# Filling an attention stack by 32 transfers inside SBUF instead of through a copy in DRAM

### What does this kernel compute?

```python
qkv = x @ W_attn
q1 = qkv[..., 0 * C:1 * C].reshape(B, T, H, hd)
k1 = qkv[..., 1 * C:2 * C].reshape(B, T, H, hd)
q2 = qkv[..., 2 * C:3 * C].reshape(B, T, H, hd)
k2 = qkv[..., 3 * C:4 * C].reshape(B, T, H, hd)
v = qkv[..., 4 * C:6 * C].reshape(B, T, H, 2 * hd)
attn1 = jnp.einsum('bthd,bshd->bhts', q1, k1) * scale
attn2 = jnp.einsum('bthd,bshd->bhts', q2, k2) * scale
score = jax.nn.softmax(attn1 - lam * attn2, axis=-1)
out = jnp.einsum('bhts,bshd->bthd', score, v)
out = (1.0 - LAMBDA_INIT) * out.reshape(B, T, E)
return out @ W_proj
```

### What does the change do?

The DRAM tensor is gone. `halves` is laid out in another way, as 1536 columns to a unit: low keys, high queries, high keys, low queries; so two of the three row blocks of the stack are each one run of 768 columns in the source. Units are worked in pairs: for each pair 4 transfers for the high keys of row block 0 are issued once both units' high keys are made, and 12 more once all four products are split. Each transfer takes one head place of two units, 32 partitions to 32 partitions. The order of the products of units 2 and 3 becomes keys, keys, queries, queries. The scores of a unit wait for all 16 transfers of its pair.

```diff
-    order += [("product_b", 0, 1), ("product_b", 1, 1), ("product_b", 0, 0), ("send_b", 0), ("product_b", 1, 0),
-              ("send_b", 1), ("stack_b", 0)]
-    for n in range(2, UNITS):
-        order += [("product_b", n, 1), ("product_b", n, 0), ("send_b", n), ("stack_b", n - 1)]
-    order += [("stack_b", UNITS - 1), ("own_rows",), ("first_split",)]
+    for pair in range(UNITS // 2):
+        order += [("product_b", n, 1) for n in (2 * pair, 2 * pair + 1)] + [("stack_keys", pair)]
+        order += [("product_b", n, 0) for n in (2 * pair, 2 * pair + 1)] + [("stack_b", pair)]
+    order += [("own_rows",), ("first_split",)]
...
-    halves = sb(mem, "qk_halves", [P, UNITS, 2, WIDE], F32R)
+    halves = sb(mem, "qk_halves", [P, UNITS, 2 * WIDE], F32R)
     HIGH, LOW = 0, 1
+    part_at = {(1, LOW): slice(0, S), (0, HIGH): slice(S, WIDE), (1, HIGH): slice(WIDE, WIDE + S),
+               (0, LOW): slice(WIDE + S, 2 * WIDE)}
...
-            pe.wait_ge(stacked[n], 16 * 5)
+            pe.wait_ge(stacked[n // 2], 16 * 4 * HU)
...
-        if kind == "send_b":
-
-            n, = at
-            sp.wait_ge(lo_made, max(nth["product_b", n, 1], nth["product_b", n, 0]))
-            nc.sync.dma_start(qk_sent[n], halves[:, n, :, :].bitcast(F32)).then_inc(sent[n], 16)
-        elif kind == "stack_b":
-
-            n, = at
-            sp.wait_ge(sent[n], 16)
-            source = qk_sent[n].rearrange("(g p) h s -> h p g s", g=HU)
-            for r, half, columns in ((0, HIGH, slice(0, WIDE)), (1, HIGH, k_part), (1, LOW, q_part),
-                                     (2, LOW, k_part), (2, HIGH, q_part)):
-                nc.sync.dma_start(stack[32 * r:32 * r + 32, n, :, columns].bitcast(F32),
-                                  source[half, :, :, columns]).then_inc(stacked[n], 16)
+        if kind in ("stack_keys", "stack_b"):
+
+            pair, = at
+            units = slice(2 * pair, 2 * pair + 2)
+            if kind == "stack_keys":
+                sp.wait_ge(hi_made, max(nth["product_b", n, 1] for n in (2 * pair, 2 * pair + 1)))
+                moves = ((0, k_part, slice(WIDE, WIDE + S)),)
+            else:
+                sp.wait_ge(lo_made, max(nth["product_b", n, 0] for n in (2 * pair, 2 * pair + 1)))
+                moves = ((1, slice(0, WIDE), slice(WIDE, 2 * WIDE)), (2, slice(0, WIDE), slice(0, WIDE)),
+                         (0, q_part, slice(S, WIDE)))
+            for r, columns, source in moves:
+                for g in range(HU):
+                    nc.sync.dma_start(stack[32 * r:32 * r + 32, units, g, columns].bitcast(F32),
+                                      halves[32 * g:32 * g + 32, units, source].bitcast(F32)).then_inc(stacked[pair], 16)
```

More of the change, by code:

```diff
@@ L1672, in attention_b @@
     k_part, q_part = slice(0, S), slice(S, WIDE)
-    sent = [signal(f"b_sent_{n}") for n in range(UNITS)]
-    stacked = [signal(f"b_stacked_{n}") for n in range(UNITS)]
+    stacked = [signal(f"b_stacked_{pair}") for pair in range(UNITS // 2)]
     placed = [signal(f"b_placed_{n}") for n in range(UNITS)]
@@ L1688, in attention_b @@
     max_t = sb(mem, "max_t_b", [HU, 2, OWN], F32R)
-    qk_sent = nc.dram_tensor("qk_sent", (UNITS, P, 2, WIDE), F32).ap()
     sides = [step for step in order if step[0] in ("values_b", "product_b")]
@@ L1824, in vector @@
             scale = 1.0 if is_key else q_scale[:, 0:1]
-            columns, width = (k_part, S) if is_key else (q_part, OWN)
+            width = S if is_key else OWN
             dve.wait_ge(q_scale_made, 1)
             dve.wait_ge(hi_made, nth[step])
-            nc.vector.scalar_tensor_tensor(halves[:, n, LOW, columns], ps[:, side_bank[step], 0:width], scale,
-                                           halves[:, n, HIGH, columns].bitcast(F32), ALU.mult,
+            nc.vector.scalar_tensor_tensor(halves[:, n, part_at[is_key, LOW]], ps[:, side_bank[step], 0:width], scale,
+                                           halves[:, n, part_at[is_key, HIGH]].bitcast(F32), ALU.mult,
                                            ALU.subtract).then_inc(lo_made, 1)
@@ L1876, in scalar @@
             act.wait_ge(products_done, nth[step])
-            columns, width = (k_part, S) if is_key else (q_part, OWN)
-            nc.scalar.activation(halves[:, n, HIGH, columns], ps[:, side_bank[step], 0:width], ACT.Copy,
+            width = S if is_key else OWN
+            nc.scalar.activation(halves[:, n, part_at[is_key, HIGH]], ps[:, side_bank[step], 0:width], ACT.Copy,
                                  scale=1.0 if is_key else q_scale[:, 0:1]).then_inc(hi_made, 1)
```

### What did one profiled run look like?

How to read it: one execution, slowest core, us unless ns; L and a number is a source line. 1 busy time by engine, 2 the same in 40 slices (tenths; PEclk the granted TensorE clock), 3 DMA queues, 4 the chain that set the end, 5 groups by cost and what they waited for, 6 DMA issues and landing times.

```text
span 742.6 us, 11119 instructions; the slowest of 8 cores (738.4 to 742.6 us)
## 1 busy us (share of the span) xinstructions
PE 694.5 (94%) x4348; PEld 396.6 (53%) x4360; DVE 470.1 (63%) x887; ACT 425.9 (57%) x687; POOL 162.4 (22%) x110
## 2 busy tenths in 40 slices
PE   2699999999999998899999899999998996998998
PEld 1244343433333343445453368888886554548997
DVE  4768769988997995876773365443445353546333
ACT  1378888888888881366776544433332224644552
POOL 2000000000005006986000024432220310006551
PEclk9799999999999999999999999999999997999999
DMA  4014000000000000000000075223321492029400
GB/s 103 0 32 140 1 1 2 1 1 1 1 2 1 1 2 1 0 1 2 2 1 1 1 245 207 87 86 100 113 86 43 111 264 51 1 77 321 156 1 30
DMA packets 12486, 42.30 MB, mean 57 GB/s; under 512 B 3233, under 2 KB 4273, under 8 KB 11922
## 3 DMA queue, kind: packets, MB, share of 16 engines
q1 hardware_dynamic: 11858, 41.03, 18.2%
q10 hardware_dynamic: 576, 0.56, 0.4%
HBM read 37.05 MB, written 3.67 MB: 55 GB/s over the span
## 4 chain that ended last, share of the span: by engine, by line
PE 84%; DVE 8%; DMA 4%; ACT 2%; issue 1%; SPq 0%; POOL 0%; DVEq 0%; ACTq 0%
PE ps L679 20%; PE ps L1430 17%; PE ps L1440 8%; PE ps L694 7%; PE ps L1137 4%; PE ps L1102 4%; PE ps L1080 4%; PE ps L672 4%; PE ps L1730 3%; PE ps L201 2%; PE ps L1786 2%; DMA qk_sent<-qk_halves 1%; PE ps L1771 1%; DVE pair_in L801 1%; DMA stack<-max_t_b 1%
## 5 line engine op out<-in xcount | busy, mean ns | idle before, releaser
L801 DVE TENSOR_SCALAR pair_in<-key_words,row_words 128x512 f32<-128x512 f32 x448 | 184.9, 489 | 19.5 <-PE ps L679 18.7
L885 ACT ACTIVATE pair_mid<-ps,row_bias 128x512 f32<-128x512 f32 x224 | 147.8, 688 | 33.7 <-PE ps L679 29.1
L679 PE MATMUL ps<-pair_in,w_hi 128*64 128x512 f16 x896 | 146.1, 391 | 2.9 <-DVE pair_in L801 2.9
L1169 DVE TENSOR_REDUCE maxes<-ps 128x2 f32<-128x1024 f32 x64 | 75.0, 1220 | 34.2 <-PE ps L1080 34.2
L679 PEld LDWEIGHTS ps<-pair_in,w_hi 128*64 128x64 f16 x896 | 51.0, 109 | 77.3 <-issue 16.3
L679 PE MATMUL ps<-pair_in,w_lo 128*64 128x512 f16 x448 | 88.5, 390 | 0.0
L1212 ACT ACTIVATE ex<-ps 128x512 f32<-128x512 f32 x112 | 61.2, 595 | 28.5 <-PE ps L1102 27.5
L1528 POOL TENSOR_TENSOR ffn_up_lo<-ffn_raw,ffn_up_hi 128x1024 fp32r<-128x1024 f32 x18 | 44.2, 2455 | 127.6 <-ACT ffn_up_hi L1502 127.6
L1481 DVE TENSOR_TENSOR ffn_down_lo<-ffn_raw,ffn_down_hi 128x512 fp32r<-128x512 f32 x32 | 47.4, 1483 | 26.8 <-ACT ffn_down_hi L1507 26.8
L694 PE MATMUL ps<-pair_mid,w_slide 128*32 128x512 f32 x512 | 61.6, 598 | 0.0
L1470 DVE TENSOR_TENSOR ffn_inner<-ffn_silu,ps 128x512 f32<-128x512 f32 (+1 forms) x32 | 17.7, 554 | 63.6 <-PE ps L1430 61.1
(11 more groups left out here) (249 smaller groups left out, 1175.6 us busy)
## 6 DMA issues: line engine op xcount, KB each, us to landing
ffn_raw<-in_w_ffn SPq DMA_DIRECT2D x32, 768.0 KB, 5.3
qk_sent<-qk_halves SPq DMA_DIRECT2D x4, 768.0 KB, 7.2
wb_qk<-in_wb_qk SPq DMA_DIRECT2D x1, 2048.0 KB, 13.3
stack<-qk_sent SPq DMA_DIRECT2D x8, 256.0 KB, 9.2
stack<-qk_sent SPq DMA_DIRECT2D x4, 384.0 KB, 7.9
lam_in<-in_lambdas SPq DMA_DIRECT2D x1, 1024.0 KB, 6.1
wb_v<-in_wb_v SPq DMA_DIRECT2D x1, 1024.0 KB, 15.6
wb_proj<-in_wb_proj SPq DMA_DIRECT2D x1, 1024.0 KB, 18.1
```

The costliest lines, as they stand in the source:

```text
L679: s = nc.tensor.matmul(ps[F2 * half:F2 * half + F2, bank + which, :], w_part[:, :], words.rearrange("p (s two) -> p s two", two=2)[:, :, o ...
L801: s = nc.vector.tensor_scalar(p.pair_in[:, (4 * n + i) % N_PAIR, :], p.key_words[:, :], p.row_words[:, row:row + 1], None, ALU.min)
L885: nc.scalar.activation(p.pair_mid[:, n % NG, which, :], ps[:, bank + which, :], ACT.Relu, bias=bias).then_inc(p.mid_made, 1)
L1169: nc.vector.tensor_reduce(maxes[:, 2 * pair:2 * pair + 2, n], ps[:, 2 * pair:2 * pair + 2, :], AX.X, ALU.max).then_inc(maxes_made, 1)
```

### How long did it take before?

| | |
|---|---|
| time, of two runs the one without a disturbed die | 744.12 us |
| profiled execution, its own time | 743.79 us |
| its span, slowest core (core 2) | 742.6 us |
| spans of the 8 cores | 738.4 to 742.6 us |
| TensorE busy in the span | 694.5 us (94%) |
| VectorE, ScalarE, GpSimd busy | 63%, 57%, 22% |
| second attention, products to projection | about 574 to 660 us |
| transfers `qk_sent<-qk_halves` | 4, of 768 KB |
| transfers `stack<-qk_sent` | 20, of 128, 256 or 384 KB |

### What was expected?

TensorE was taken to bound the kernel where the change acts. 5.3 us of waiting and 2.7 us of lost clock, together 8.0 us, were to bring 744.1 us to 736 us, between 731 and 743 us.

### Did it help?

Change in run time: -0.71%.

| | before | after |
|---|---|---|
| time, median | 743.98 us | 738.88 us |
| ratio, 95% interval | | 0.9929 (0.9914 to 0.9944) |
| span of the profiled execution, slowest core (core 2 in both) | 742.6 us | 738.2 us |
| spans of the 8 cores | 738.4 to 742.6 us | 733.3 to 738.2 us |

The kernel became faster by 0.7%, inside the forecast range.

A forecast was written before the change was run, and what follows sets the result against it.

The forecast's parts named there:

- the forecast wait of 5.3 us: TensorE's wait at the first exponent scores for the transfer putting the turned maxima into the stack; 5.3 us, predicted to vanish.
- the round trip: Stack filling: the copy into DRAM, 3.1 MB, and the fetches waiting on it; removing it should empty the queues before the maxima.
- the issue behind ten stack transfers: Before the exponent scores: maxima ready by 608.8 us, their transfer issued at 610.07 us, behind the last ten stack transfers.
- the 11.11 us that these had waited for the copy: Stack filling: the last ten stack transfers in the queue had waited 11.11 us for the copy in DRAM.
- the traffic: Before the exponent scores: the maxima's transfer lands 8.53 us after its issue, among the stack transfers' traffic.
- The 3 us estimated for the transfer on idle engines: Maxima's transfer after the change: issued at 608.8 us, 3 us to land, there before TensorE finishes other work at 613.4 us.
- 2.7 us of lost clock: TensorE's clock in the 8 us from 616 us: 3.2 us lost through idle time, of which 2.7 us come back.
- 0.5 us under VectorE's maxima: Exponent scores: the part of the 3.2 us of lost clock not counted as gain, since it hides under VectorE's maxima.
- The stack's end: Stack filling: 4.6 MB take 14.4 to 22 us from 583 us, ending before 606 us, with queues empty for the maxima.
- The feared slowing: Stack filling: 32-partition transfers at half rate, 150 GB/s, first pair 3 to 4 us late, kernel 748 us; no separate chance given.

### Why was the prediction right in direction and range, and 3 us too large?

The measured outcome is 738.88 us against 743.98 us before, ratio 0.9929; forecast were 736 us, between 731 and 743 us.

**The cause of the gain: 3.1 MB of copies no longer keep the DMA engines busy when the maxima's transfer needs them.** The forecast said that this small transfer lands late among the stack's traffic, and that without the copy it would find free engines. That was right. On the slowest core the first exponent score came 37.0 us after the first query product before and 31.5 us after; the forecast wait of 5.3 us vanished. In the kernel before with the fetches' wait for their own copies taken away (they read unit 0's) the ratio was 1.0001; with three of the four copies left out as well it was 0.9953, and the change itself on the same chip had 0.9956. So the bytes did it, and neither the direct transfers nor the new order of products were needed for it. Put back into the new kernel as transfers that nobody reads, the copies took 1.7 of the about 3 us that the average core had gained, and on the four cores with an undisturbed clock the first exponent score came at 33.7 to 33.9 us instead of 31.4 to 31.5. The ratio of the slowest cores mostly hid this (0.9963); in that run's trace no core's clock fell afterwards. With all the bytes the new kernel is still a little ahead of the old one; its earlier first transfers may be why, which was not tried.

**What the forecast mixed in: the queue and the round trip.** It named three obstacles, the issue behind ten stack transfers, the 11.11 us that these had waited for the copy, and the traffic. The reading itself was off: only the last five of the ten depended on that copy, and SyncE never waited longer than 4.8 us for one. With that wait taken away the last of them was issued about 4 us earlier and the time did not move (ratio 1.0001). With the maxima's transfer issued from ScalarE's queue it took 6.67 us all the same on one core; the waits on the eight cores were 0.2 to 3.4 us instead of 2.5 to 6.2 us, on another chip, and the time did not move either (ratio 0.9994, up to 0.26% of gain not excluded). In the kernel before, three cores (3, 4 and 6) issued that transfer as soon as ScalarE had the maxima, and TensorE still waited 2.5 to 3.8 us. So the traffic is the main part; a share for the order in the queue is not ruled out. The 3 us estimated for the transfer on idle engines was not measured; after the change it was in place within 4.5 us (issued at 609.75, scores at 614.2 us without a wait).

**The step that failed: 2.7 us of lost clock would come back.** The forecast took the idle time before the first exponent score as the only cause of the low clock after it, and reckoned that clock back whole but for 0.5 us under VectorE's maxima. On the slowest core nothing came back: first to last exponent score took 35.1 us before and 35.2 us after. The pieces can be read from cores without them. Where neither the new wait nor a drop is present, these scores take 32.4 us (two cores of the run in which ScalarE issued the maxima's transfer), so 35.1 - 32.4 = 2.7 us was indeed the price of the low clock before. After the change TensorE meets VectorE's maxima of unit 1, which until then had been finished under the long wait: 1.4 us idle, 33.7 - 32.4 = 1.3 us of the scores. On three of eight cores the clock then fell to its lower level again (0.65 on average in 616 to 619 us on the slowest), which costs 35.2 - 33.7 = 1.5 us. The 1.3 and 1.5 us together take the 2.7 us away.

With those maxima turned one step later the wait shrank, no core dropped, and the ratio was 0.9931 against 0.9956 for the change on the same chip. The intervals overlap, so that the 1.9 us are not proven for the slowest core; averaged over all eight cores the span was 737.3 against 738.3 us. The times of the change itself fit too. In three of its twelve executions no core's mean clock over the span was under 0.988, and these took 736.5 us, close to the forecast 736; in the other nine at least one core stood at 0.986, and they took 738.6 to 740.2 us. Where in the kernel the clock fell in those is known for the profiled one alone.

**The stack's end was forecast too early, without harm.** It was put before 606 us, at 213 to 320 GB/s. The fill ran at 195 to 227 GB/s with the engines full, the last transfer was issued at 606.5 us and the engines fell idle before 609 us. ScalarE had the maxima at 609.8 us, so 1 us of margin remained, and the scores wanted them at 614.2 us.

**The feared slowing did not come.** Transfers from 32 partitions to 32 partitions were priced at 150 GB/s at worst, which would have made the first pair late. They ran at about the same 195 to 227 GB/s as the fetches from DRAM into the same stack (212 to 226 GB/s with three copies left out), and the first pair's scores never waited. With the copies' bytes put back into the new kernel they did wait, 0.4 to 1.9 us: the margin of the first pair is real but thin.

### What carries over to other kernels?

A small transfer that ends a wait can be late because the engines are full, and then a queue of its own or an earlier issue may bring little, here nothing that the time showed; count the bytes that are in flight when it is issued and try taking some away. When only the slowest core is timed, look at all cores of the trace: the average showed a cost that the slowest one hid. When a long wait is removed, look for the waits that had ended under it: here the next stood 1.4 us long directly behind, and behind that a table load. Price the clock after a removed wait as a chance for each core, not as a certainty, and remember that the slowest of eight sets the time.

### What was not expected of the hardware?

The clock drops on some cores and not on others that do the same. After the change all eight cores idled the same 1.4 us, and three dropped to the lower level while five did not; when the unchanged kernel was profiled again, on another chip, two did. What decides is not shown. On that chip all drops behind this wait, two in this run and four with the copies left out, were on cores 4 to 7, and none on cores 0 to 3, whose clock had been lower in the 38 us before (0.93 to 0.95 against 1.00). The Trainium skill, "TensorE: Matmul & The Clock Gate", section "What's actually happening", calls the number of cold matmuls (those at the lower clock) at a kernel's start run-variable, since the gate's window runs freely of the kernel. The two lengths within one execution, 33.7 and 35.2 us, would fit such a cause; no run here tests it.

Drops elsewhere came and went too. In the second feed-forward, from the last exponent score to the end, all eight cores took 88.7 to 88.9 us before, with the clock at 0.83 from 670 to 680 us. After it four of them took 87.3 to 87.4 us without that drop; the slowest was not one of these. These are two executions, and it is not shown that the change did it. Core 3, then core 2, after the change, 660 to 680 us:

```profile
660.00:680.00 20.00, 17.61 (x130) 16.67 (x130) 13.37 (x14) 11.16 (x21) 13.75 (x6) 1.00 0.98 300
```

```profile
660.00:680.00 20.00, 17.35 (x113) 15.63 (x112) 13.21 (x17) 11.60 (x23) 10.18 (x5) 0.91 0.98 335
```

Filling the same stack from SBUF or from DRAM goes at about the same rate: 203 GB/s in 604 to 608 us after the change, 221 GB/s in the same stretch with the copies left out, both with the engines' share above 1.0. But the direct transfers cost SyncE more to issue: 32 with a median of 600 ns, against 437 ns for each of the 20 fetches.
